# Column attention: one GpSimd sum in place of two chunks for the softmax denominators, and a strip for the reciprocals

**Profiler page.** One profiled execution on the slowest core, in us unless ns is written; L12 is line 12 of the kernel. 1 busy time (PEld: TensorE's weight loads), 2 busy tenths in 40 slices (PEclk: granted clock), 3 DMA queues, 4 the chain that ended last, 5 costly groups with the idle time before them and its releaser, 6 DMA issues. The chain is left out here.

```text
span 1948.4 us, 28891 instructions
## 1 busy us (share of the span) xinstructions
PE 1803.9 (93%) x10088; PEld 1351.5 (69%) x10088; DVE 1368.3 (70%) x2579; ACT 739.4 (38%) x1406; POOL 531.4 (27%) x367
## 2 busy tenths in 40 slices
PE   4999999999978999999999625999999999999996
PEld 2555555555537898898988524888888878888885
DVE  6888889888756888888887555675555555555643
ACT  2666667667652222222222102333333323233321
POOL 4233332223220000000000003244444343535342
PEclk9999999999998999999999656999999999999998
DMA  6454555444501111101111122233334433334231
GB/s 179 125 132 114 127 133 128 118 114 115 145 9 44 44 48 50 65 32 65 45 52 66 45 85 82 92 113 103 114 103 134 122 101 120 119 98 125 92 105 25
DMA packets 116491, 181.59 MB, mean 93 GB/s; under 512 B 31128, under 2 KB 31128, under 8 KB 116384
## 3 DMA queue, kind: packets, MB, share of 16 engines
q1 hardware_dynamic: 99872, 145.04, 25.6%
q0 software_dynamic: 7808, 18.36, 4.5%
q10 hardware_dynamic: 8704, 16.78, 2.3%
HBM read 104.36 MB, written 25.17 MB: 66 GB/s over the span
## 5 line engine op out<-in xcount | busy, mean ns | idle before, releaser
L488 DVE TENSOR_REDUCE maxima<-ps_s 128x1 fp32r<-128x512 f32 x512 | 317.7, 684 | 76.1 <-PE ps_s L553 68.3
L1467 POOL TENSOR_TENSOR w_lo<-w_raw,w_hi 128x512 fp32r<-128x512 f32 x128 | 223.5, 1746 | 429.0 <-ACT w_hi L1460 417.2
L395 ACT ACTIVATE probs<-ps_st 128x512 f32<-128x512 f32 x512 | 272.1, 605 | 110.2 <-PE ps_st L561 110.2
L1675 DVE CAST hidden_hi<-hidden 128x512 fp32r<-128x512 f32 x128 | 56.8, 444 | 304.2 <-ACT hidden L1625 155.3
L1625 ACT ACTIVATE hidden<-ps_h 128x512 f32<-128x512 f32 x128 | 76.6, 599 | 462.2 <-PE ps_h L1748 462.2
L553 PE MATMUL ps_s<-k_stack,q_stack 96*128 96x512 f32 x512 | 237.2, 469 | 14.4 <-DMA q_stack<-q_nat 9.5
L553 PEld LDWEIGHTS ps_s<-k_stack,q_stack 96*128 96x128 f32 x512 | 158.2, 309 | 117.0 <-DVE maxima L488 61.4
L1474 DVE TENSOR_TENSOR w_lo<-w_raw,w_hi 128x512 fp32r<-128x512 f32 x128 | 217.1, 1697 | 0.0
L561 PE MATMUL ps_st<-q_stack,k_stack 97*128 97x512 f32 x512 | 205.2, 404 | 6.0 <-DMA q_stack<-maxima 4.4
L1748 PE MATMUL ps_h<-rows_t_hi,w_hi 128*128 128x512 f32 x512 | 206.0, 402 | 4.8 <-issue 3.4
L1748 PE MATMUL ps_h<-rows_t_lo,w_hi 128*128 128x512 f32 x512 | 203.8, 398 | 0.0
(11 more groups left out here) (235 smaller groups left out, 3447.9 us busy)
## 6 DMA issues: line engine op xcount, KB each, us to landing
w_raw<-in_L_ffn_W SPq DMA_DIRECT2D x64, 1024.0 KB, 7.4
k_stack<-k_nat SPq DMA_DIRECT2D x128, 128.0 KB, 2.6
q_stack<-q_nat SPq DMA_DIRECT2D x120, 128.0 KB, 2.6
ctx_nat<-in_ctx SPq DMA_DIRECT2D x32, 256.0 KB, 3.0
k_stack<-k_nat SPq DMA_DIRECT2D x128, 64.0 KB, 2.2
mem_raw<-in_ctx SPq DMA_DIRECT2D x16, 512.0 KB, 3.7
xhat_d<-xhat ACTq DMA_DIRECT2D x16, 512.0 KB, 3.6
out_x<-x_res ACTq DMA_DIRECT2D x16, 512.0 KB, 4.4
```

The lines of the kernel that those rows point to most:

```text
L395: nc.scalar.activation(probs[:, k % 2, h, :], ps_st[n % RING][:], ACT.Exp, scale=SCALE).then_inc(ring_read, 1)
L488: nc.vector.tensor_reduce(maxima[:, h, j:j + 1], ps_s[n % RING][:], AX, ALU.max).then_inc(reduced, 1)
L1467: self.nc.gpsimd.tensor_tensor(self.w1[1][:, r], self.raw(t)[0], self.w1[0][:, r], ALU.subtract).then_inc(self.w1_lo_done, 1)
```

**Starting point.**

- median of 3 runs: 1951.1 us (1950.89 to 1953.42)
- the profiled execution: 1950.66 us, its span 1948.4 us
- mean granted TensorE clock: 0.963 of full speed
- busy share of the span: PE 93%, DVE 70%, ACT 38%, POOL 27%
- denominators, L574: 1024 matmuls, 133.3 us busy, 592 ns mean
- values, L571: 1024 matmuls, 136.3 us busy, 604 ns mean
- maxima, L488: 512 reductions, 317.7 us busy, 684 ns mean
- reciprocals, L497: 64 of 128 x 256, 111.3 us busy, 1742 ns mean

**Task.**

```python
def _L0_xattn_ref(q, k, v):
    b, d, m = q.shape
    c = v.shape[1]
    h = N_HEAD
    qh = q.reshape(b * h, d // h, m)
    kh = k.reshape(b * h, d // h, -1)
    vh = v.reshape(b * h, c // h, -1)
    scale = 1.0 / jnp.sqrt(jnp.asarray(d // h, dtype=q.dtype))
    qk = jnp.einsum('bdm,bdn->bmn', qh, kh) * scale
    sm = jax.nn.softmax(qk, axis=-1)
    ret = jnp.einsum('bmn,bcn->bcm', sm, vh)
    return ret.reshape(b, c, m)
...
    x = x + jnp.tanh(g_xattn[0]) * _L0_xattn_ref(_layernorm(x, axis=-1), ctx_2048, ctx_2048)
    x = x + jnp.tanh(g_ffn[0]) * _L0_ffn_ref(_layernorm(x, axis=-1), L0_ffn_W_up, L0_ffn_W_down, L0_ffn_W_gate, L0_ffn_W_expert)
    x = x + jnp.tanh(g_xattn[1]) * _L1_xattn_ref(_layernorm(x, axis=-1), ctx_2048, mask_BxS2_bk0)
    x = x + jnp.tanh(g_ffn[1]) * _L1_ffn_ref(_layernorm(x, axis=-1), L1_ffn_Wg, L1_ffn_bg, L1_ffn_W1, L1_ffn_W2)
```

**Change tried.** GpSimd adds the probabilities of a tile's first two chunks into `sums`, and the denominators are made from chunk 2, chunk 3 and `sums`: three groups of four products in place of four. The value products stay one group per chunk. `probs` has three buffers in place of two. The denominators of a tile, equal in the 32 rows of a head, are cut to one row per head and laid by a transfer as a strip of 128 x 16, VectorE inverts that, and two transfers (through DRAM) spread the reciprocals over 128 partitions; the last two tiles keep the full reciprocal. The heads are interleaved in the context's tile (partition 4r + h in place of 32h + r), so that K is stacked by three transfers for all heads in place of eight. The maxima run four products ahead in place of two, the first maxima are sent ahead of a load of x, and the other work of each engine is placed anew among the chunks.

```diff
--- before.py
+++ after.py
@@ -137,7 +137,7 @@
     return c
 
 
-def column_attention(nc, c, x_in, ctx_in, x_res, weights, raw, raw_loaded):
+def column_attention(nc, c, x_in, ctx_in, x_res, weights, raw, raw_loaded, recip_d):
     D = x_in.shape[2]
     TOK = x_in.shape[0] * x_in.shape[1]
     TILES = TOK // P
@@ -148,12 +148,15 @@
     NT = D // P
     QUAD = 4
     RING = 3
-    AHEAD = 2
+    AHEAD = 4
+    CHUNKS = 3
+    DENS = 3
+    STRIP = D // ROWS
     QUADS = TILES // QUAD
     NORM_STEPS = RSQRT_STEPS + 1
     SCALE = float(np.float32(1.0) / np.sqrt(np.float32(ROWS)))
     x_t = row_major(x_in).rearrange("(t p) d -> p t d", p=P)
-    ctx_t = row_major(ctx_in).rearrange("(t p) d -> t p d", p=P)
+    ctx_t = row_major(ctx_in).rearrange("(t h r) d -> t r h d", h=HEADS, r=ROWS)
 
     with ExitStack() as ctx:
         def sb(name, shape, dt=F32):
@@ -169,7 +172,8 @@
         k_stack = sb("k_stack", [STACK + 1, 3, HEADS, D], F32R)
         q_stack = sb("q_stack", [STACK + 1, 3, HEADS, D], F32R)
         v_nat = sb("v_nat", [P, 2, NT, P])
-        probs = sb("probs", [P, 2, HEADS, D])
+        probs = sb("probs", [P, CHUNKS, HEADS, D])
+        sums = sb("sums", [P, HEADS, D])
         maxima = sb("maxima", [P, HEADS, NT], F32R)
         stats = sb("stats", [P, 6])
         mean_var = sb("mean_var", [P, 2, QUAD, 2])
@@ -178,9 +182,10 @@
         fence = sb("fence", [P, 1])
         tmp3 = sb("tmp3", [P, 3, QUAD])
         even = sb("even", [P, 2, D])
-        denominators = sb("denominators", [P, 2, D])
+        denominators = sb("denominators", [P, D])
+        strip = sb("strip", [P, STRIP])
+        recip_strip = sb("recip_strip", [P, STRIP])
         recip = sb("recip", [P, D])
-        scaled = sb("share", [P, D])
         ps_s = [ctx.enter_context(nc.psum_tensor(f"ps_s{n}", [P, D], F32)) for n in range(RING)]
         ps_st = [ctx.enter_context(nc.psum_tensor(f"ps_st{n}", [P, D], F32)) for n in range(RING)]
         ps_od = [ctx.enter_context(nc.psum_tensor(f"ps_od{n}", [P, D], F32)) for n in range(2)]
@@ -188,7 +193,7 @@
         x_loaded = [sem(f"x_loaded{q}") for q in range(QUADS)]
         ctx_loaded = [sem(f"ctx_loaded{n}") for n in range(3)]
         first_x = sem("first_x")
-        first_k = [sem(f"first_k{h}") for h in range(HEADS)]
+        first_k = sem("first_k")
         first_q = [sem(f"first_q{h}") for h in range(HEADS)]
         second_q = sem("second_q")
         stacked = [sem(f"stacked{n}") for n in range(3)]
@@ -199,8 +204,12 @@
         preset = sem("preset")
         s_done, reduced = sem("s_done"), sem("reduced")
         ring_filled, ring_read = sem("ring_filled"), sem("ring_read")
-        pv_done, evacuated = sem("pv_done"), sem("evacuated")
+        num_done, den_done, summed = sem("num_done"), sem("den_done"), sem("summed")
+        even_out, den_out = sem("even_out"), sem("den_out")
+        strip_landed, strip_done = sem("strip_landed"), sem("strip_done")
+        recip_stored, recip_landed = sem("recip_stored"), sem("recip_landed")
         recip_done, scaled_done, x_added = sem("recip_done"), sem("scaled_done"), sem("x_added")
+        BY_STRIP = TILES - 2
 
         block = ctx.enter_context(nc.Block())
 
@@ -214,17 +223,17 @@
 
         def wait_stacked(eng, t, heads):
             if t == 0:
+                eng.wait_ge(first_k, 48)
                 for h in heads:
-                    eng.wait_ge(first_k[h], 32)
                     eng.wait_ge(first_q[h], 32)
             elif t == 1:
-                eng.wait_ge(stacked[1], 128)
+                eng.wait_ge(stacked[1], 48)
                 eng.wait_ge(second_q, 128)
             else:
-                eng.wait_ge(stacked[t % 3], 256 * (t // 3 + 1) - (256, 128, 0)[t % 3])
-
-        def k_landed(t, h):
-            return first_k[h] if t == 0 else stacked[t % 3]
+                eng.wait_ge(stacked[t % 3], 176 * (t // 3 + 1) - (176, 128, 0)[t % 3])
+
+        def k_landed(t):
+            return first_k if t == 0 else stacked[t % 3]
 
         def q_landed(t, h):
             return first_q[h] if t == 0 else second_q if t == 1 else stacked[t % 3]
@@ -269,12 +278,33 @@
                 sp.wait_ge(k_lo_ready, t + 1)
                 if t >= 3:
                     sp.wait_ge(ring_filled, item(t - 3, NT - 1, HEADS - 1) + 1)
-                for h in every:
-                    hi, lo = (k_nat[rows_of(h), t % 2, n, :].bitcast(F32) for n in range(2))
-                    sp.dma_start(k_stack[0:2 * ROWS, t % 3, h, :].bitcast(F32),
-                                 hi.unsqueeze(1).broadcast_to([ROWS, 2, D])).then_inc(k_landed(t, h), 16)
-                    sp.dma_start(k_stack[2 * ROWS:STACK, t % 3, h, :].bitcast(F32), lo
-                                 ).then_inc(k_landed(t, h), 16)
+                hi, lo = (k_nat[:, t % 2, n, :].bitcast(F32) for n in range(2))
+                for n in range(2):
+                    sp.dma_start(k_stack[n:2 * ROWS:2, t % 3].bitcast(F32), hi).then_inc(k_landed(t), 16)
+                sp.dma_start(k_stack[2 * ROWS:STACK, t % 3].bitcast(F32), lo).then_inc(k_landed(t), 16)
+
+            def take_strip(t):
+                if t < 0 or t >= BY_STRIP:
+                    return
+                sp.wait_ge(den_out, t + 1)
+                wait(sp, strip_done, t)
+                sp.dma_start(strip[:], denominators[0:P:ROWS, :]).then_inc(strip_landed, 16)
+
+            def store_strip(t):
+                if t < 0 or t >= BY_STRIP:
+                    return
+                sp.wait_ge(strip_done, t + 1)
+                wait(sp, recip_landed, 16 * t)
+                sp.dma_start(recip_d.rearrange("h (c j) -> (h c) j", j=STRIP), recip_strip[:]
+                             ).then_inc(recip_stored, 16)
+
+            def spread_recip(t):
+                if t < 0 or t >= BY_STRIP:
+                    return
+                sp.wait_ge(recip_stored, 16 * t + 16)
+                wait(sp, scaled_done, t)
+                sp.dma_start(recip[:], bass.AP(tensor=recip_d.tensor, offset=0, ap=[[D, HEADS], [0, ROWS], [1, D]])
+                             ).then_inc(recip_landed, 16)
 
             def move_max(t, h):
                 if t >= TILES:
@@ -290,20 +320,25 @@
             load_ctx(2)
             stack_k(0)
             stack_k(1)
+            move_max(0, 0)
+            move_max(0, 1)
             load_x(1, 0, QUAD, x_loaded[1])
-            for h in every:
-                move_max(0, h)
+            move_max(0, 2)
+            move_max(0, 3)
             load_x(2, 0, QUAD, x_loaded[2])
             for t in range(TILES):
                 load_ctx(t + 3)
                 stack_k(t + 2)
                 move_max(t + 1, 0)
+                store_strip(t - 2)
                 stack_q(sp, t + 2)
+                spread_recip(t - 2)
                 move_max(t + 1, 1)
                 move_max(t + 1, 2)
                 if t % QUAD == 1 and t // QUAD + 3 < QUADS:
                     load_x(t // QUAD + 3, 0, QUAD, x_loaded[t // QUAD + 3])
                 move_max(t + 1, 3)
+                take_strip(t - 1)
                 if t == TILES - 6:
                     for n in raw:
                         sp.dma_start(raw[n][:], weights[n].rearrange("(k p) n -> p k n", p=P)
@@ -325,14 +360,26 @@
                 nc.gpsimd.tensor_tensor(q_nat[:, t % 2, 0, :], xhat[:, t % 2, :], q_nat[:, t % 2, 1, :],
                                         ALU.subtract).then_inc(q_lo_ready, 1)
 
+            def add_chunks(t):
+                for h in every:
+                    pool.wait_ge(ring_read, item(t, 1, h) + 1)
+                    if h == 0:
+                        wait(pool, den_done, DENS * t)
+                    nc.gpsimd.tensor_tensor(sums[:, h, :], probs[:, NT * t % CHUNKS, h, :],
+                                            probs[:, (NT * t + 1) % CHUNKS, h, :], ALU.add).then_inc(summed, 1)
+
             def residual(t):
                 if t < 0:
                     return
-                pool.wait_ge(recip_done, 2 * t + 2)
-                wait(pool, x_added, t)
-                nc.gpsimd.tensor_tensor(scaled[:], even[:, t % 2, :], recip[:], ALU.mult).then_inc(scaled_done, 1)
+                pool.wait_ge(even_out, t + 1)
+                if t < BY_STRIP:
+                    pool.wait_ge(recip_landed, 16 * t + 16)
+                else:
+                    pool.wait_ge(recip_done, 2 * (t - BY_STRIP) + 2)
+                nc.gpsimd.tensor_tensor(even[:, t % 2, :], even[:, t % 2, :], recip[:], ALU.mult
+                                        ).then_inc(scaled_done, 1)
                 pool.wait_ge(scaled_done, t + 1)
-                nc.gpsimd.tensor_tensor(x_res[:, t, :], scaled[:], x_res[:, t, :], ALU.add).then_inc(x_added, 1)
+                nc.gpsimd.tensor_tensor(x_res[:, t, :], even[:, t % 2, :], x_res[:, t, :], ALU.add).then_inc(x_added, 1)
 
             nc.gpsimd.memset(k_stack[STACK:STACK + 1].rearrange("o n h d -> o (n h d)").bitcast(F32), -1.0
```

(154 more changed lines are left out.)

**After the run.** The kernel now needs 1.5% more time.

The changed kernel takes 1979.88 us (median of 4 runs, 1974.92 to 1985.46) against 1951.12 us before. The ratio is 1.0146, with a 95% interval of 1.0115 to 1.0176: slower, where 1921 us had been forecast. The span of the profiled execution went from 1948.4 to 1975.8 us.

A forecast was written before the change was run, and what follows sets the result against it. The prediction took TensorE to bound the kernel, busy 99.86 us of 100. From 1951.1 us it took 28.5 for denominator products and 4 at the start, and added 2 at the end: 1920.6, forecast as 1921 us, range 1911 to 1932.

The forecast's parts named there:

- TensorE sets the pace: Column attention in steady state: TensorE is busy 99.86 us of 100 at full clock, a tile taking about 16.7 us.
- one group of four products less: Denominators' products on TensorE: one of four groups leaves each tile, 32 x 0.89 = 28.5 us, all on the path.
- GpSimd has room for its four adds: GpSimd per tile: four adds of about 1.28 us, 5.1 us more, staying under 11 of 15.8 us.
- the sums are needed a phase later: GpSimd's sums in each tile: needed only a whole phase later; no cost was put in the forecast.
- VectorE loses its reciprocals: VectorE per tile: two reciprocals of 1.74 us go, which TensorE never waited for, so nothing is gained.
- The start saves perhaps 4 us: Start: three K transfers for eight and earlier first maxima cut waits on q_stack and k_stack by perhaps 4 us.
- The end loses 2 us: End: the last two tiles' full reciprocals stand one behind the other, which may give back 2 us.
- The other side: SyncE's queue: Q transfers behind the strip's store make TensorE wait 1.2 us per tile, 38 us, 1959 us; slower 0.05.

**Why the prediction was wrong.**

**The cause of the slower time.** The change does take work off TensorE, and a calm tile, one in which TensorE waits for nothing, is shorter: 15.98 us in place of 16.6. But new stalls, and the lower clock behind them, took 53.2 us in the column attention, which is more than the 22.9 us gained. One kind (six tiles, 25.4 us) comes from small VectorE operations that wait for GpSimd, the other (four tiles, 20.2 us) from a large load ahead of a small transfer. With the small operations left out and the load moved, the kernel took 1933.5 us against 1951.4 us before (ratio 0.9904, interval 0.9888 to 0.9921); with neither, 1979.9 us against 1951.1. That kernel leaves out work that the result needs; with the load moved and nothing left out it took 1957.9 us, still 0.3% more than before. Both kinds come from where work was placed (the first from GpSimd's work and VectorE's chain falling together, the second from the order of SyncE's queue), and neither from the denominators' products.

A third stall was not taken out by any run: one tile of 22.7 us (6.7 us beyond a calm one), in which TensorE waited 3.5 us for Q behind the loads of two 1 MB weights, where the kernel before waited 0.5 us.

**The first stall: small VectorE operations behind GpSimd (27 us).** GpSimd went from 148 to 277 us busy out of 500 us. Once in four tiles VectorE refines the inverse square root for the layer norm in nine Newton operations with two SBUF operands of 128 x 4 elements. Before the change one of the nine met a GpSimd operation and took 1.29 us, and every fourth tile was 0.55 us longer; now three or four do, with 1.2 to 2.4 us each, where 0.16 us is their time alone. Three of them in a row stand ahead of maxima that TensorE waits for: they took 3.8 us, and once 5.0 us, where half a microsecond was due, and TensorE stood for 2.1 to 3.4 us. With these nine operations left out the kernel took 1952.5 us in place of 1979.9. With nine reductions of one operand in the same places it took 1955.8 us, and none of those took over 0.158 us beside the same GpSimd work. The Trainium skill has the same rule on the page "SBUF — State Buffer", section "Who interferes with whom": a VectorE instruction with two SBUF inputs contends with a GpSimd instruction that reads SBUF, and one with at most one SBUF input, outside the two-port modes, does not. The traces agree, with 1.2 to 2.4 us against 0.158 us for the reductions. That a single operand is not enough by itself shows at the start of the changed kernel: a tensor_scalar of 128 x 4 integers took 1.18 us and ended with one of GpSimd's adds.

**The second stall: a 1 MB load ahead of a 2 KB transfer (22 us).** The new order has the transfer of a tile's last maxima 0.6 us behind the load of x in SyncE's queue (3.8 us before), and the strip, the context and three K transfers of 256 KB close behind. The maxima then landed up to 11.7 us after their issue (4.8 us at most before), and TensorE stood up to 4.9 us for them. With the load of x moved behind the maxima and the strip, and nothing else changed, the kernel took 1957.9 us in place of 1979.9, and no wait for the maxima's transfer was left. By the Trainium skill, page "DMA: Bandwidth & Descriptors", section "Queues, rings and completion order", each DMA engine takes up the descriptors of one issuing queue in their order; that the 2 KB issued 0.6 us behind the 1 MB load were waited for until 10.4 us after their issue fits with this. How much of the delay is due to the load alone and how much to the K transfers being larger and three in place of eight was not tried apart: with the load moved the K transfers still land in 6.0 us (5.8 with the load in its old place) and the maxima in 4.5 us in the median, 12.0 at most, so a long queue is left, which costs nothing where nobody waits.

**The clock adds to what a wait costs.** In the changed kernel, behind every wait of TensorE of 2 us and more between 60 and 560 us, the granted clock fell from 2.4 to 1.2 GHz for 3.4 to 6.9 us. The waits there are 29.6 us in all, and the tiles with them 53.2 us longer. It is not a fixed price: in the kernel with the Newton operations moved together, one wait of 1.58 us was followed by some 7 us at 1.2 GHz and its tile was 4.6 us longer, while behind two others as long, and behind one of 2.11 us, the clock stayed at 2.4 GHz and the tiles were 1.9 to 2.4 us longer. Over 60 to 560 us the mean granted clock is 1.00 before, 0.95 with the change, 0.98 with either the nine operations left out or the load moved, and 0.99 with both. TensorE starts 2992 products in that time before, 2576 with the change and 2826 with both, so in these kernels the clock is lower where TensorE waits, and not where it does most.

**Why moving the nine operations gave next to nothing.** With the whole chain in one place where GpSimd is idle the kernel took 1977.2 us: the operations went back to 0.16 us, but ten in a row were 2 us in which no maxima were made, and TensorE waited 1.6 to 1.9 us in each of six tiles.

**The prediction's steps, one by one.**

- TensorE sets the pace, and one group of four products less is 0.89 us per tile, 28.5 us in all: this holds for calm tiles only, and there the size was less. A calm tile lost 0.62 us. The maxima's scores running four products ahead in place of two take 0.23 us back: with two, and no Newton operations, a calm tile took 15.75 us, 0.85 us under before. Why a longer lead makes the tile longer was not settled.
- GpSimd has room for its four adds, and the sums are needed a phase later: true, and beside the point. The step that failed is that the prediction asked whether GpSimd has the time, and not whom GpSimd holds up while it works; that was put at nothing and cost some 27 us. One of the small operations took 1.29 us already in the kernel before, and every fourth tile there took 17.15 us in place of 16.60.
- VectorE loses its reciprocals, which TensorE never waited for, so that gives nothing: true for the reciprocals. But VectorE's chain was laid anew in the same change, and this was passed over as without cost. With GpSimd's adds kept and the chain where GpSimd is idle, each operation took 0.16 us, so it is the place of the chain beside GpSimd's work that mattered.
- The start saves perhaps 4 us: it lost 1.7 us. Waits on the transfers of Q alone were 14.5 us from 10 to 45 us, where Q, K and maxima together had taken 15.7 us. The wait for the first maxima is gone, as forecast (4.4 us before), but Q's second set came later, and at 48 us TensorE waited 5.0 us for VectorE, which had four tiles' statistics and the first guess at their inverse square roots to make ahead of the next maxima.
- The end loses 2 us: it lost 0.1 us.
- The other side was that SyncE's queue makes TensorE wait 1.2 us per tile for the Q transfers, 1959 us: the right queue, but for the most part the wrong transfer. One wait for Q, of 3.5 us, came from 60 to 560 us, and its tile was 6.7 us longer; those for the maxima behind the load of x were 12.3 us, and with the clock they cost some 22 us. The prediction's sum had no term for them.

**What to carry to other kernels.**

When work is added to GpSimd, look up which VectorE operations with two SBUF operands run beside it, however small they are, and what waits behind them. Where a small transfer feeds the engine that sets the pace, read the issue queue for what stands ahead of it: a large load that nobody needs soon belongs behind it. Count a stall of TensorE at more than its length, since its clock can fall behind it: for waits of 0.9 us and more a tile here was longer by 1.1 to 2.9 times the wait in it. The 0.6 us that each of four calm tiles gains are spent by one wait of 2.1 us, whose tile is 4.1 us longer.

**What the runs showed of the hardware.**

A VectorE operation on four elements per partition with two SBUF operands took up to 2.44 us beside GpSimd's tensor_tensor, the length of about two of them (1.27 us each), while a reduction of the same elements stayed at 0.158 us or less. A tensor_scalar with one SBUF operand of four integers took 1.18 us beside it. Of waits of TensorE of 1.58 us, one was followed by some 7 us at 1.2 GHz and two by none. A 2 KB transfer took from 1.8 to 12.0 us to land; in the median 2.0 us with K in transfers of 64 and 128 KB, and 4.5 to 4.8 us with K in transfers of 256 KB and the strip's beside them.
